# A four-layer block: y0's sum of squares moved to VectorE, and the instruction queues of the middle stage put in another order

## The edit

On ScalarE the squares of y0 go away; VectorE computes them with one `tensor_tensor_reduce`, and 1/std of x2 by a reciprocal of the std in place of a second power on GpSimd. The second product `rxg` is split between ScalarE and VectorE. On TensorE the folds of the even weights stand ahead of the MLP, the bias rows and epsilon columns of y1 and y2 ahead of the first transposes, the four dense weight products in the waits around the last product of q1, the centred expert weights one place later each, and the residual's product ahead of y2's last one. Some PSUM banks change, and five idle matmuls that keep the clock up become two. The diff, cut:

```diff
-IDLE = dict(x1=6, x4=5, x4T=1)
+POWERS = ["x1", "k1", "v1", "x2_std", "y0", "y1", "y2", "q1", "dense", "x4"]
+
+IDLE = dict(x1=6, x4=2, x4T=1)
...
-B_Y = (3, 5, 4)
-B_ODD = (0, 1, 0)
+B_DW = 5
+B_X2NT = 1
+B_Y = (4, 5, 4)
+B_ODD = (0, 3, 0)
...
-            v2 = variance("x2")
-            root("x2_std", v2, half).then_inc(M["ln_power"], 1)
-            pool.wait_ge(M["ln_power"], power("x2_std")[1])
-            g.tensor_tensor(scaled_eps[:], power("x2_std")[0], eps_y[:], ALU.mult).then_inc(M["scaled_eps"], 1)
-            root("x2", v2, neghalf).then_inc(M["ln_power"], 1)
+            root("x2_std", variance("x2"), half).then_inc(M["ln_power"], 1)
             rstd_of("y0")
...
             pe.wait_ge(M["center_set"], 1)
-            folded(0, 0).then_inc(F["fold"], 1)
+            folded(0, 0)
+            folded(1, 2)
             pe.wait_ge(M["heads_sb"], 1)
             transpose(bank(B_T), AO[:]).then_inc(F["headsT"], 1)
             pe.wait_ge(ld["mlp"], 16)
             spread_column(bank(B_DOWN), m("b2"))
-            pe.wait_ge(M["fold_sb"], 1)
-            pe.matmul(ps[:, B_W0CC, D:2 * D], center[:], fold[:, 0, :], start=True, stop=True).then_inc(F["w0cc"], 1)
-
+            folded(2, 3).then_inc(F["fold"], 1)
             def up(j):
                 pe.matmul(bank(B_UP[j]), m("w1")[:, D * j:D * j + D], AT[:], start=True, stop=True).then_inc(F["up"], 1)
...
                 last = down(j)
             last.then_inc(F["down"], 1)
-            pe.wait_ge(M["w0cc_sb"], 1)
-            folded(1, 2)
-            folded(2, 3).then_inc(F["fold"], 1)
...
+            pe.wait_ge(M["fold_sb"], 2)
+            pe.matmul(ps[:, B_W0CC, D:2 * D], center[:], fold[:, 0, :], start=True, stop=True).then_inc(F["w0cc"], 1)
...
             pe.wait_ge(M["x2T_sb"], 1)
+            pe.wait_ge(M["w0cc_sb"], 1)
             pe.matmul(bank(B_Y[0]), XT[:], w0cc[:], start=True, stop=True).then_inc(F["y"], 1)
...
-            pe.wait_ge(M["fold_sb"], 2)
             product(0, 1, 2)
...
             product(2, 3, 4).then_inc(F["prod"], 1)
             pe.wait_ge(M["late2_sb"], 1)
             pe.matmul(bank(B_RX), center[:], late2[:, D:2 * D], start=True, stop=True).then_inc(F["rx"], 1)
-            pe.wait_ge(ld["dense"], 16)
-            dense_weights()
+            centered_row(bank(B_Y[1]), m("fb")[:, 2:3])
+            eps_column(B_Y[1], D, "y1")
+            pe.wait_ge(M["y0s"], 1)
+            centered_row(bank(B_Y[2]), m("fb")[:, 4:5])
+            eps_column(B_Y[2], D, "y2")
             pe.wait_ge(M["x2n"], 1)
             transpose(bank(B_X2NT), XN[:]).then_inc(F["x2nT"], 1)
             pe.wait_ge(M["yn"], 1)
             transpose(bank(B_T), YN[:]).then_inc(F["yT"], 1)
-
             pe.wait_ge(M["h_sb"], 1)
-            centered_row(bank(B_Y[1]), m("fb")[:, 2:3])
-            eps_column(B_Y[1], D, "y1")
             pe.matmul(bank(B_Y[1]), hT[:, 0, :], fold[:, 1, :], start=False, stop=False)
             pe.wait_ge(M["prod_sb"], 1)
             pe.wait_ge(M["gT_sb"], 1)
             pe.matmul(bank(B_Y[1]), gT[:, 0, :], prod[:, 0, :], start=False, stop=True).then_inc(F["y"], 1)
...
             pe.wait_ge(M["h_sb"], 2)
-            centered_row(bank(B_Y[2]), m("fb")[:, 4:5])
-            eps_column(B_Y[2], D, "y2")
             pe.matmul(bank(B_Y[2]), hT[:, 1, :], fold[:, 2, :], start=False, stop=False)
             pe.matmul(bank(B_Y[2]), gT[:, 0, :], prod[:, 1, :], start=False, stop=False)
-            pe.wait_ge(M["rxg_sb"], 1)
+            pe.wait_ge(M["rxg_sb"], 2)
             odd_product(0)
             odd_product(1)
             pe.wait_ge(M["yn"], 2)
             transpose(bank(B_T), YN[:]).then_inc(F["yT"], 1)
...
-            pe.wait_ge(M["odd_sb"], 1)
-            queries(gT[:, 0, :], odd[:, 0, :], start=True)
+            pe.wait_ge(M["odd_sb"], 2)
+            pe.wait_ge(M["resT_sb"], 1)
+            queries(resT[:], rx[:], start=True)
             eps_column(B_Q1, 2 * D, "q1")
             pe.wait_ge(M["gT_sb"], 2)
             pe.matmul(bank(B_Y[2]), gT[:, 1, :], prod[:, 2, :], start=False, stop=True).then_inc(F["y"], 1)
+            queries(gT[:, 0, :], odd[:, 0, :])
+            queries(gT[:, 1, :], odd[:, 1, :])
             odd_product(2)
-            pe.wait_ge(M["resT_sb"], 1)
...
-            queries(gT[:, 1, :], odd[:, 1, :])
             pe.wait_ge(M["yn"], 3)
             transpose(bank(B_T), YN[:]).then_inc(F["yT"], 1)
...
             last.then_inc(F["kv"], 1)
+            pe.wait_ge(ld["dense"], 16)
+            dense_weight(0)
             pe.wait_ge(M["odd_sb"], 3)
             pe.wait_ge(M["gT_sb"], 3)
             queries(gT[:, 2, :], odd[:, 2, :], stop=True).then_inc(F["q1"], 1)
...
+            for i in range(1, HALF):
+                last = dense_weight(i)
+            last.then_inc(F["dense_w"], 1)
             pe.wait_ge(M["kvx_sb"], 1)
...
-            pe.wait_ge(ld_w1[0], 16)
-            centered_w1(0)
...
-            centered_w1(1)
+            pe.wait_ge(ld_w1[0], 16)
+            centered_w1(0)
             pe.wait_ge(M["dense_w_sb"], 1)
...
             last.then_inc(F["dense"], 1)
+            centered_w1(1)
             keep_clock(B_R4, "x4")
...
-            act.wait_ge(F["w0cc"], 1)
-            a.copy(w0cc[:], ps[:, B_W0CC, D:2 * D]).then_inc(M["w0cc_sb"], 1)
             for j in range(4):
                 act.wait_ge(F["up"], j + 1)
                 a.activation(H1[:, j, :], bank(B_UP[j]), ACT.Gelu, bias=m("b1")[:, j:j + 1]).then_inc(M["up_sb"], 1)
+            act.wait_ge(F["w0cc"], 1)
+            a.copy(w0cc[:], ps[:, B_W0CC, D:2 * D]).then_inc(M["w0cc_sb"], 1)
...
-            act.wait_ge(M["scaled_eps"], 1)
-            act.wait_ge(M["y0s"], 1)
-            a.activation(square[:, 0:D], Y0[:], ACT.Square, scale=float(1 / np.sqrt(D)), bias=scaled_eps[:],
-                         accum_out=sumsq[:, 0:1]).then_inc(M["ln_sumsq"], 1)
+            act.wait_ge(F["prod"], 1)
+            a.copy(prod[:].rearrange("p n d -> p (n d)"), bank(B_PROD, 3 * D)).then_inc(M["prod_sb"], 1)
             act.wait_ge(F["rx"], 1)
             a.copy(rx[:, 0:D], bank(B_RX)).then_inc(M["rx_sb"], 1)
-            act.wait_ge(F["prod"], 1)
-            a.copy(prod[:].rearrange("p n d -> p (n d)"), bank(B_PROD, 3 * D)).then_inc(M["prod_sb"], 1)
+            a.activation(rxg[:, 0:D], bank(B_RX), ACT.Copy, scale=tg[:, 2:3]).then_inc(M["rxg_sb"], 1)
...
+            act.wait_ge(F["dense_w"], 1)
+            a.copy(dense_w[:].rearrange("p e d -> p (e d)"), ps[:, B_DW, :]).then_inc(M["dense_w_sb"], 1)
             act.wait_ge(F["q1T"], 1)
             a.activation(qT[:], bank(B_T), ACT.Relu, bias=l("lb"), scale=l("lg")).then_inc(M["q1T_sb"], 1)
...
+            a.activation(dummy[:, 2:3], one[0:1], ACT.Silu)
             w1_copy(0)
-            a.activation(dummy[:, 2:3], one[0:1], ACT.Silu)
-            w1_copy(1)
             act.wait_ge(F["dense"], 1)
             sum_squares("dense", bank(B_DENSE, D + 1))
+            w1_copy(1)
             act.wait_ge(F["x4c"], 1)
...
+            dve.wait_ge(F["headsT"], 1)
+            v.tensor_tensor(AT[:], bank(B_T), f("bv").to_broadcast([D, TOK]), ALU.add).then_inc(M["AT_sb"], 1)
+            for gr in range(3):
+                weight_sum(1, gr)
             dve.wait_ge(F["fold"], 1)
             v.tensor_copy(fold[:, 0, :], bank(B_FOLD)).then_inc(M["fold_sb"], 1)
-            dve.wait_ge(F["headsT"], 1)
-            v.tensor_scalar(AT[:], bank(B_T), f("bv"), None, ALU.add).then_inc(M["AT_sb"], 1)
-            for gr in range(3):
-                weight_sum(1, gr)
+            v.tensor_copy(fold[:, 1:3, :].rearrange("p n d -> p (n d)"), ps[:, B_FOLD, 2 * D:4 * D]).then_inc(M["fold_sb"], 1)
             normalize("k1", kn[:], k1_)
             normalize("v1", vn[:], v1_).then_inc(M["knvn"], 1)
             dve.wait_ge(M["tanh_sb"], 1)
+            dve.wait_ge(M["rx_fixed"], 1)
+            v.tensor_scalar(rxg[:, D:RXW], rx[:, D:RXW], tg[:, 2:3], None, ALU.mult).then_inc(M["rxg_sb"], 1)
             dve.wait_ge(F["down"], 1)
             v.scalar_tensor_tensor(X[:], bank(B_DOWN), tg[:, 0:1], X[:], ALU.mult, ALU.add).then_inc(M["x2"], 1)
             dve.wait_ge(M["x2"], 1)
             stats("x2", X[:])
-            dve.wait_ge(F["fold"], 2)
-            v.tensor_copy(fold[:, 1:3, :].rearrange("p n d -> p (n d)"), ps[:, B_FOLD, 2 * D:4 * D]).then_inc(M["fold_sb"], 1)
+            dve.wait_ge(M["ln_var"], STATS.index("x2") + 1)
+            v.tensor_scalar(scaled_eps[:], mv[:, STATS.index("x2"), 1:2], FFN_EPS, None, ALU.mult).then_inc(M["scaled_eps"], 1)
             dve.wait_ge(F["y"], 1)
             dve.wait_ge(M["late2_sb"], 1)
             std, n_std = power("x2_std")
             dve.wait_ge(M["ln_power"], n_std)
             v.scalar_tensor_tensor(Y0[:], late2[:, 0:D], std, bank(B_Y[0]), ALU.mult, ALU.add).then_inc(M["y0s"], 1)
-
-            normalize("x2", XN[:], X[:]).then_inc(M["x2n"], 1)
+            dve.wait_ge(M["scaled_eps"], 1)
```

(62 more changed lines are left out.)

## The computation

```python
def _L0_ffn_ref(x, qweights, scales, biases, lora_a, lora_b, ln_gamma, ln_beta):
...
    def _qlora_linear(x, q, scale, bias, la, lb):
        w = _dequant(q, scale)
        base = jnp.einsum('btd,od->bto', x, w) + bias
        lora = jnp.einsum('btr,or->bto', jnp.einsum('btd,rd->btr', x, la), lb)
        return base + lora
...
    h = x
    for blk in range(3):
        i0, i1 = (2 * blk, 2 * blk + 1)
        y = _qlora_linear(h, qweights[i0], scales[i0], biases[i0], lora_a[i0], lora_b[i0])
        y = _layernorm(y, ln_gamma[blk], ln_beta[blk])
        y = jax.nn.gelu(y, approximate=False)
        y = _qlora_linear(y, qweights[i1], scales[i1], biases[i1], lora_a[i1], lora_b[i1])
        h = y + h
    return h
...
x = x + jnp.tanh(g_xattn[0]) * _L0_xattn_ref(_layernorm(x, axis=-1), ctx_1024, ...)
x = x + jnp.tanh(g_ffn[0]) * _L0_ffn_ref(_layernorm(x, axis=-1), ...)
x = x + jnp.tanh(g_xattn[1]) * _L1_xattn_ref(_layernorm(x, axis=-1), ctx_1024, ctx_1024, ...)
x = x + jnp.tanh(g_ffn[1]) * _L1_ffn_ref(_layernorm(x, axis=-1), ...)
```

## Where the time went without the edit

| | |
|---|---|
| median of 3 runs | 55.65 us (55.43 to 58.66) |
| the profiled execution's own time | 55.63 us |
| its span, slowest core (all cores) | 53.9 us (53.2 to 53.9) |
| busy: PE, PEld, DVE, ACT, POOL | 47.5, 38.3, 26.7, 20.4, 19.7 us |
| share of the chain that ended last: PE, DMA, DVE, ACT, POOL | 65%, 9%, 7%, 5%, 3% |
| granted TensorE clock, both dies | 1.000 |

### One profiled run, no edit

One profiled execution on the slowest core, in us unless ns is written; L12 is line 12 of the kernel. 1 busy time (PEld: TensorE's weight loads), 2 busy tenths in 40 slices (PEclk: granted clock), 3 DMA queues, 4 the chain that ended last, 5 costly groups with the idle time before them and its releaser, 6 DMA issues.

```text
span 53.9 us, 1235 instructions; the slowest of 8 cores (53.2 to 53.9 us)
## 1 busy us (share of the span) xinstructions
PE 47.5 (88%) x432; PEld 38.3 (71%) x432; DVE 26.7 (49%) x95; ACT 20.4 (38%) x58; POOL 19.7 (37%) x71
## 2 busy tenths in 40 slices
PE   2996499998999989999989899789999999999920
PEld 0354358787897968979365755189999999999910
DVE  2032537378837359710244391625836648437720
ACT  4511300179571453285230993016521430431300
POOL 4795703999100965486104001240594000000000
PEclk9999999999999999999999999999999999999999
DMA  0394998999989999999400000000000000000001
GB/s 0 81 138 142 248 301 285 295 288 303 331 273 329 305 313 309 232 280 271 135 5 0 0 0 0 0 0 0 0 0 0 0 18 0 0 0 0 0 0 49
DMA packets 5638, 6.65 MB, mean 123 GB/s; under 512 B 672, under 2 KB 3872, under 8 KB 5632
## 3 DMA queue, kind: packets, MB, share of 16 engines
q1 hardware_dynamic: 5632, 6.57, 43.6%
HBM read 6.50 MB, written 0.07 MB: 122 GB/s over the span
## 4 chain that ended last, share of the span: by engine, by line
PE 65%; DMA 9%; DVE 7%; ACT 5%; POOL 3%; issue 3%; SPq 1%; DVEq 0%; ACTq 0%
PE ps L704 16%; PE ps L719 10%; DMA ctxp<-in_ctx 9%; PE ps L400 4%; POOL rstd L285 3%; PE ps L630 3%; PE ps L678 3%; PE ps L606 2%; PE ps L499 2%; DVE mx L890 2%; PE ps L528 2%; PE ps L665 2%; PE ps L532 2%; PE ps L557 2%; PE ps L414 2%
## 5 line engine op out<-in xcount | busy, mean ns | idle before, releaser
L704 PE MATMUL ps<-XT,ew 128*128 128x128 f32 x76 | 9.7, 276 | 0.0
L704 PEld LDWEIGHTS ps<-XT,ew 128*128 128x128 f32 x76 | 9.0, 192 | 0.0
L719 PE MATMUL ps<-ew,am 128*128 128x128 f32 (+1 forms) x48 | 6.7, 278 | 0.0
L285 POOL TENSOR_TENSOR rstd<-sumsq,neghalf 128x1 f32<-128x1 f32 x5 | 2.8, 552 | 9.1 <-ACT square L755 8.7
L719 PEld LDWEIGHTS ps<-ew,am 128*128 128x128 f32 (+1 forms) x48 | 6.0, 191 | 0.1
L410 PE MATMUL ps<-zeros 128*128 128x512 bf16 x12 | 4.4, 506 | 1.0 <-DVE zeros L865 1.0
L1013 DVE TENSOR_TENSOR am<-ps,sg 128x384 f32<-128x384 f32 x4 | 2.2, 557 | 3.1 <-PE ps L704 2.9
L285 POOL TENSOR_TENSOR rstd<-mv,neghalf 128x1 f32<-128x1 f32 x5 | 2.7, 555 | 1.3 <-DVE mv L847 1.1
L410 PEld LDWEIGHTS ps<-zeros 128*128 128x128 bf16 x12 | 1.3, 123 | 2.6 <-issue 1.3
L863 DVE TENSOR_TENSOR YN<-ps,rstd 128x128 f32<-128x128 f32 x3 | 0.9, 291 | 4.5 <-POOL rstd L285 4.5
L1004 DVE SCALAR_TENSOR_TENSOR X<-ps,wexp,X 128x128 f32<-128x128 f32 x8 | 2.8, 345 | 0.7 <-PE ps L719 0.3
(11 more groups left out here) (222 smaller groups left out, 107.1 us busy)
## 6 DMA issues: line engine op xcount, KB each, us to landing
ew<-in_w SPq DMA_DIRECT2D x4, 384.0 KB, 7.6
ew<-in_w SPq DMA_DIRECT2D x4, 320.0 KB, 7.1
ew<-in_w SPq DMA_DIRECT2D x8, 128.0 KB, 5.6
mlp<-in_mlp SPq DMA_DIRECT2D x1, 521.0 KB, 7.2
qw<-in_qw SPq DMA_DIRECT2D x1, 384.0 KB, 5.5
ew<-in_w SPq DMA_DIRECT2D x8, 48.0 KB, 6.7
late<-in_late SPq DMA_DIRECT2D x1, 271.0 KB, 7.5
ctxp<-in_ctx SPq DMA_DIRECT2D x1, 256.0 KB, 5.1
```

The lines of the kernel that those rows point to most:

```text
L285: return g.tensor_tensor(power(name)[0], src, exponent[:], ALU.pow)
L704: last = pe.matmul(dst, ew1[:, e // 2, at:at + 128], XT[:], start=True, stop=True)
L719: last = pe.matmul(ps[:, B_OE + e % 2, 0:D], am[0:kn_, e % 2, j, :], ew2[0:kn_, e, j, :], start=(i == 0), stop=(i == NCHUNK - 1))
```

## Forecast, written ahead of the run

The prediction took the stretch from x2 to the experts to be bound by latency. Its terms, 0.1 + 0.1 + 0.35 for y0, y1 and y2, gave about 0.55 us less, so 55.1 us, range 54.5 to 55.7.

## Measured

New time over old: 0.9942, so faster.

The kernel after takes 55.47 us (median of 20 runs, 54.95 to 55.87) beside 55.80 us for the kernel before; the ratio is 0.9942, with a 95% interval of 0.9913 to 0.997. That is 0.32 us less (0.17 to 0.49), where 0.55 us had been forecast. The time lies inside the stated range, 0.37 us above the predicted 55.1 us.

What follows compares the result with a forecast made beforehand.

Steps and rivals of the forecast that it cites:

- y0: At y0's norm after x2: squares on VectorE in 0.35 to 0.45 us, one engine hop less, gain 0.1 us.
- y1: Between y0's transpose and y1's products: bias row and epsilon column move into the earlier wait, about 0.1 us gained.
- y2: At y2's transpose: with its bias row gone from ahead of the odd products, Gelu comes some 0.35 us earlier.
- the dense products: From q1 on: the dense weights fit in TensorE's waits, so moving them was counted as nothing.
- Ahead of x2: Before the second residual stream's write: the earlier folds were off the path, so nothing was counted.
- latency bound: From x2 to the experts: four norms in a row, each a round trip through five engines, bind the kernel.
- The experts and the clock: Centred expert weights still fill the wait for the attention's scaling, counted as nothing; the full clock should stay so.

## Afterwards

### Why the prediction was right in its direction and too large in its gain

The kernel became faster, as forecast, by 0.32 us (0.17 to 0.49) and not by 0.55 us. The traces show 0.36 us, inside the measured interval. From the second residual stream (x2) to the fourth it shrank from 17.65 to 17.42 us, by 0.23 us: 0.09 at y0, nothing at y1, 0.22 gained at y2's round and 0.08 given back in it. Another 0.13 us was gained just ahead of x2; what lies further ahead can't be compared, since the cores start apart by more than that.

**The main cause.** The largest part of the gain comes from taking the bias row of y2 off TensorE's queue ahead of the odd products. ScalarE can then copy the odd products' results before y1's scaled tile has been transposed, and is free when the transpose ends. From that tile's scaling to the second Gelu it took 0.94 us before and 0.72 us after. With this row and its epsilon column alone put back it took 0.94 us again, and the stretch from x2 to the fourth stream took 17.87 us in place of 17.42, more than the whole gain, since the new order lets a query product wait for both copies.

**What made it possible.** The row needs a wait to stand in, and y0's wait was full of the dense products (0.87 us). With them put back there beside the rows, the first Gelu began 0.42 us later and the stretch took 17.84 us at full clock, though the second Gelu still came 0.71 us after its scaling. I had counted nothing for moving them, which is right for the sum but hid that the gain at y2 can't be had without it in this order. It also hid a danger: the dense products took the place of a filler in the wait for q1's norm, and in the execution traced without any filler there the clock fell on five of eight cores, for 1.4 to 2.1 us more.

**Ahead of x2: wrong, a term put at nothing that is 0.13 us.** I counted nothing for the stretch ahead of x2, since the folds there were off the path. I had looked at TensorE's moves alone. The change also touches two instructions of VectorE on the path: the bias of the attention's output is added with a `tensor_tensor` (0.29 us instead of 0.35), and the write of x2 has one wait instruction less in front of it (0.04 us behind the last product instead of 0.11). Both differences are the same on all eight cores, and in every run that kept these two edits and went at full speed. No run put either of them back alone, so the parts are read from the durations and not shown by an experiment. That this gain came on top is luck for the forecast: without it the sum was 0.23 us, less than half of what I had predicted.

**y0: right.** I expected 0.1 us from squares on VectorE, with the reciprocal and the normalised x2 nearly filling the time of the power. The pass took 0.35 us, the scaling started 0.09 us earlier, and with the squares back on ScalarE the stretch took 17.50 us, 0.08 us more. The time then was 0.9976 of the kernel before (0.9952 to 1.0001), which is too wide to show so little.

**y1: wrong, a term of 0.1 us that is 0.** I took the bias row's 0.42 us in the chain for a cost and thought a part of it would come back. TensorE worked through the row while ScalarE computed the Gelu. From the Gelu's end to the squares it is 0.64 us with the row in front and 0.64 us without it, since an idle TensorE begins the product 0.14 us after the Gelu's end and takes 0.46 us for it, where in the queue behind the row it began 0.20 us after the Gelu's end and took 0.40. With y1's row put back alone nothing moved (17.42 us). A chain that runs through a busy queue names the instruction ahead, not what would be waited for without it.

**y2: the right move, the wrong wait, and mis-sized: 0.14 instead of 0.35 us.** I took the 0.34 us between the scaled tile and the end of the odd products for time that the transpose lost, and with it the Gelu. The transpose's end moved by 0.06 us only, from 0.74 to 0.68 us after the start of the scaling. The rest of what the second Gelu gained was a wait that I had not named: ScalarE was still copying the odd products' results when the transpose had ended. The trace of the kernel before already bounded the gain: for y0 the way from scaling to Gelu took 0.85 us with a scaling of 0.43 us, so with y1's scaling of 0.29 us at least 0.71 us remain of the 0.94, and at most 0.23 us could come back. My 0.35 us was the shift of the second Gelu on the clock. It was 0.31 us in fact, but it contains what y0 had gained before, which I had added already. Last, 0.08 us of it were lost again. From the Gelu's start to y2's squares it took 1.04 us before and 1.12 us after. Little of this is the query product that still stood ahead of y2's last one: with that query moved behind it was 1.10 us, so the query is worth 0.02 us. The other 0.06 us is TensorE's start: in the kernel before, the product followed in a full queue 0.06 us after the Gelu's end, and an idle TensorE starts it 0.14 us after. With the query moved the third Gelu then came 0.45 us late, because TensorE had no room behind y2's product either.

**The premise "latency bound" was only half true.** It holds for y0, y1 and q1. Around y2 ScalarE's copies stood ahead of the Gelu, and TensorE's queue is as long as the chain itself, about 0.1 us short of it, so products can't be shifted freely there.

**The experts and the clock: as forecast.** The way from y2's squares to the fourth stream took 9.34 us in both kernels, so the other moves behind y2 brought nothing and cost nothing, and the granted clock stayed at 1.00.

### What to carry to other kernels

Before counting a gain, work out the floor of one round of the chain from another round in the same trace (same steps, nothing in the way), and count per step and not by the clock, so that no earlier gain is counted twice. Ask of every engine that takes part in a step, and not of the busiest alone, when it was free for it. Go through the diff for every instruction on the path, a wait included, and give each a term. Put fillers where TensorE is idle for something else, take them from where its queue is as long as the chain, and look at what a wait loses as well: a filler taken out of it can cost the clock. Where the cores start apart by more than the effect, measure from an instruction that both kernels share.

### What the runs showed of the hardware that was not expected

- A product that meets an idle TensorE is no faster to its result than one that follows in a busy queue. From the Gelu's end to the squares it took 0.64 us with an idle TensorE (0.14 us of issue and 0.46 us), 0.64 us in the queue behind y1's row (0.20 us and 0.40 us), and 0.58 us in the queue ahead of y2's squares in the kernel before.
- A short hole in TensorE's work went with the loss of the clock: with the dense products taken out of the wait for q1's norm, it was busy for 1.54 of 2.40 us there instead of 2.18 of 2.30. The granted clock went from 1.00 to 0.50 (from 2.4 to 1.2 GHz) on five of eight cores, on two of them late in a microsecond in which TensorE had been busy for 0.34 us, on the other three about 1.2 us later; three cores with the same instructions kept it. Several cores lost it in each of the three executions. The Trainium skill, "TensorE: Matmul & The Clock Gate", Part 1, says that a monitor gates the clock by how busy TensorE was; the trace agrees, with these two levels.
- One execution ran at half speed on six cores (19.3 us busy instead of 9.7 for the same products, 448 ns each instead of 276), while the record of the granted clock said 1.00 for them. The Trainium skill, on the same page under "Seeing it yourself", warns that the clock events of a trace have been seen to be unreliable; here the products' durations were what told.
- In two runs cores 6 and 7 had a granted clock of 0.81 from about 48 us on, for 4.1 us in the middle of the experts' unbroken products, and 1.00 again behind it. The Trainium skill, on the same page in Part 1, states a limit of 13/16 of the clock for a whole die once three of its cores run dense products; 13/16 is 0.81. Here the other two cores of that die stayed at 1.00, and so did all eight cores through the experts in the traces of the kernels before and after.
- VectorE took 0.35 us to add a column to a 128x128 tile of PSUM as `tensor_scalar` and 0.29 us as `tensor_tensor` with the column broadcast, on all eight cores.
